# A two-layer gated transformer on one core: slot block with the value bias in a matmul, and the second attention's last heads reordered

## The edit

In the slot block the folded value bias `bvo` is accumulated on TensorE by a product with the identity, and ScalarE copies the slot values out. The value part of the attention weights is loaded into buffers of its own (`raw_v`), and its low part is computed at the start of the second attention. The second channel half of the key input's affine step goes to VectorE, and ScalarE's order is changed. In the second attention's last batch, units from 10 on follow a written-out order (`tail`): scores 14 and 15 are issued ahead, the 15th in `pK`; two normalizations go to VectorE; the heads 6 and 7 have buffers of their own; weight transpositions stand between the heads. The last batch's output bias is added to x earlier, the maximum is taken from centred rows times the row's factor, and the feed-forward scale is finished in this block, where the Silu table is loaded too.

```diff
@@ slots0
-            sp.dma_start(raw1[:, :, INNER:3 * INNER], a["L1_xattn_Wkv"]...)
+            sp.dma_start(raw1[:, :, INNER:2 * INNER], a["L1_xattn_Wkv"][:, 0:INNER]...)
+            for c in range(DC):
+                sp.dma_start(raw_v[c], a["L1_xattn_Wkv"][c * P:(c + 1) * P, INNER:2 * INNER]).then_inc(s["raw_v"], DMA)
...
+            def val_out(p):
+                act.wait_ge(s["val"], p + 1)
+                nc.scalar.copy(val[:, p, :], ps[:, p, 0:D]).then_inc(s["val_sb"], 1)
...  ScalarE's queue
             slots_out(0)
             sigmoid(2)
+            sigmoid(3)
             tanh(2)
+            val_out(0)
             slots_out(1)
-            sigmoid(3)
             tanh(3)
+            val_out(1)
             slots_out(2)
+            val_out(2)
             slots_out(3)
-            kv_affine(0)
-            kv_affine(1)
+            kv_affine()
+            kv_high(0)
+            val_out(3)
+            kv_high(1)
...  VectorE's queue
             new_slots(1)
-            low(4)
             candidate(3)
-            slot_values(0)
             new_slots(2)
-            low(5)
             residual(0)
             c_norm(1, of_x, "res", 1)
-            slot_values(1)
...
-            slot_values(2)
...
-            slot_values(3)
...
+            kv_affine()
             kv_low(0)
...  TensorE
             def project_out(p):
                 pe.wait_ge(s["snewT_sb"], p + 1)
+                nc.tensor.matmul(ps[:, p, 0:D], ident[:, :], bvo[:, :], start=True, stop=False)
                 for k in range(DC):
-                    last = nc.tensor.matmul(ps[:, p, 0:D], ..., start=(k == 0), stop=(k == DC - 1))
+                    last = nc.tensor.matmul(ps[:, p, 0:D], ..., start=False, stop=(k == DC - 1))
@@ attention1
+            sp.wait_ge(s["w_lo"], 2)
             (feed-forward weights are loaded)
...  VectorE, at the start
+            for half in range(2):
+                lo, hi = 2 * INNER + half * 512, 2 * INNER + (half + 1) * 512
+                for c in range(DC):
+                    last = nc.vector.tensor_tensor(w_lo[:, c, lo:hi], raw_v[c][...], w_hi[:, c, lo:hi].bitcast(F32), ALU.subtract)
+                last.then_inc(s["w_lo"], 1)
...  TensorE, last batch from unit 10 on
+            def tail():
+                scores(n + 12, g + 6, 12)
+                project_k(b, (B - 1) % 2, 7, (s["k_lo"], g + 7))
+                turn_probs(n + 11, 11)
+                project_q(b, (B - 1) % 2, 7)
+                out_project(b, 4)
+                scores(n + 13, g + 6, 13)
+                turn_probs(n + 12, 12)
+                scores(n + 14, g + 7, 14)
+                scores(n + 15, g + 7, 15, pK[:, :])
+                values(b, 5)
+                turn_probs(n + 13, 13)
+                turn_w(0)
+                turn_probs(n + 14, 14)
+                turn_w(1)
+                turn_probs(n + 15, 15, bank=pQ)
+                out_project(b, 5)
+                values(b, 6, *tail_hi)
+                values(b, 7, bank=pQ)
+                turn_d(0)
+                out_project(b, 6)
+                out_project(b, 7, *tail_oT)
+                turn_x3(b - 1, bank=pK)
+                turn_w(2)
+                turn_w(3)
+                turn_d(1)
+                turn_d(2)
+                pe.wait_ge(s["x3_sb"], b)
+                turn_x3(b, kvn)
+                pe.wait_ge(s["xspread"], 1)
+                nc.tensor.matmul(pK[:, 0:P], spread, ident[:, :], start=True, stop=True).then_inc(s["xrow"], 1)
...  ScalarE, the end of its tail
+                out_turned(g + 6, 6)
+                out_turned(g + 7, 7, tail_oT[0], pQ)
+                nc.scalar.activation(warm[:, :], clips[:, 0:1], ACT.Silu).then_inc(s["warm"], 1)
+                x3_out(b - 1, pK)
+                wt_out(2)
+                wt_out(3)
+                dT_out(1)
+                dT_out(2)
+                last_normed()
+                x3_out(b)
...  VectorE, the middle and end of its tail (bias_in(b) adds g * bo to x at unit 6)
+                divide(n + 14, 14)
+                normed(n + 14, 14)
+                divide(n + 15, 15)
+                normed(n + 15, 15)
...
+            def last_finish():
+                m = B - 1
+                dve.wait_ge(s["X"], m + 1)
+                nc.vector.scalar_tensor_tensor(out=tiles(x_sb, m), in0=flat(pX[:, :, :]), scalar=g_x, in1=tiles(x_sb, m), op0=ALU.mult, op1=ALU.add)
+                out_stats(m)
+                aggregate(m + 1, stats_o, moments_o, var_eps_o, "_o", TT)
+                for t in range(TT):
+                    last = nc.vector.tensor_scalar(ob[:, t, :], x_sb[:, TT * m + t, :], moments_o[:, t, 0:1], None, ALU.subtract)
+                last.then_inc(s["centred"], 1)
+                nc.vector.tensor_reduce(row_max[:, :], ob[:, :, :], AX_X, ALU.max, apply_absolute_value=True)
+                nc.vector.tensor_tensor(amax[:, m:m + TT], row_max[:, :], rstd_o[:, :], ALU.mult)
+                nc.vector.tensor_reduce(xmax[:, 0:1], amax[:, :], AX_X, ALU.max)
+                nc.vector.tensor_scalar(spread, ones_row[:, :], xmax[:, 0:1], None, ALU.mult)
+                dve.wait_ge(s["xrow"], 1)
+                nc.vector.tensor_reduce(xmax[:, 1:2], pK[:, 0:P], AX_X, ALU.max)
+                nc.vector.tensor_scalar(xscale[:, 0:1], xmax[:, 1:2], clips[:, 0:1], 1.0 / QMAX, ALU.mult, ALU.mult)
+                nc.vector.reciprocal(xscale[:, 1:2], xscale[:, 0:1])
@@ ffn1
-            (the Silu warm-up on ScalarE; xmax, spread, xscale and its reciprocal on VectorE; the spread's product on TensorE)
             nc.vector.tensor_scalar(x8[:, 0, 1, :], xT3[:, 1, 0:CH], xscale[:, 1:2], None, ALU.mult)
+            nc.vector.tensor_copy(xT[:, 0, :, :], x8[:, 0, :, :]).then_inc(s["xT_first"], 1)
             (gu_scale)
-            nc.vector.tensor_copy(xT[:, 0, :, :], x8[:, 0, :, :]).then_inc(s["xT_first"], 1)
```

More of the change, by code:

```diff
@@ L1144, in high @@
                     act.wait_ge(s["raw"], 2 * DMA)
-                if hi <= INNER:
+                if lo >= 2 * INNER:
+                    if i == 4:
+                        act.wait_ge(s["raw_v"], 2 * DMA)
+                    for c in range(DC):
+                        last = nc.scalar.copy(w1_hi[:, c, lo:hi], raw_v[c][:, lo - 2 * INNER:hi - 2 * INNER])
+                    last.then_inc(s["raw_hi"], 1)
+                elif hi <= INNER:
                     nc.scalar.mul(w1_hi[:, :, lo:hi], raw1[:, :, lo:hi], DH ** -0.5).then_inc(s["raw_hi"], 1)
@@ L1311, in c_apply, with kv_affine @@
                 last.then_inc(s[done], 1)
+            def kv_affine():
+                dve.wait_ge(s["kv"], 2)
+                dve.wait_ge(s["snew"], 2)
+                for side in range(2):
+                    last = nc.vector.tensor_scalar(kvf[:, 1, side * T:(side + 1) * T], ps[:, 4, side * T:(side + 1) * T], cols["gamma"][:, side, 1:2],
+                                                   cols["beta"][:, side, 1:2], ALU.mult, ALU.add)
+                last.then_inc(s["kvf1"], 1)
             def kv_low(c):
@@ L1792, in dT_out, with last_normed @@
                 nc.scalar.copy(dT[0:rows, i0:i1, :].rearrange("p i d -> p (i d)"), pT[0:rows, t % 2, :].bitcast(BF16)[:, 0:(i1 - i0) * D]).then_inc(s["dT_sb"], 1)
+            def last_normed():
+                act.wait_ge(s["centred"], 1)
+                act.wait_ge(s["rstd_o"], B)
+                for t in range(TT):
+                    last = nc.scalar.mul(kvn[:, t, :], ob[:, t, :], rstd_o[:, t:t + 1])
+                last.then_inc(s["xn3"], 1)
+            def tail():
+                b = B - 1
+                n, g = U1 * b, H1 * b
+                out_turned(g + 4, 4)
+                turned(n + 10, g + 5, 10)
+                exps(n + 12, 12)
+                k_high(b, 7)
+                turned(n + 11, g + 5, 11)
+                q_high(b, 7)
+                normed(n + 12, 12)
+                turned(n + 12, 0, 12, tail_hi[0])
+                exps(n + 13, 13)
+                normed(n + 13, 13)
+                exps(n + 14, 14)
+                exps(n + 15, 15, pK[:, :])
+                out_turned(g + 5, 5)
+                turned(n + 13, 0, 13, tail_hi[0])
+                turned(n + 14, g + 6, 14)
+                turned(n + 15, g + 6, 15, bank=pQ)
+                wt_out(0)
+                wt_out(1)
+                out_turned(g + 6, 6)
[8 more added lines that the diff above has]
+                x3_out(b)
             def batch(b, par, first, last):
                 for u in range(U1):
+                    if last and u == TAIL:
+                        tail()
+                        return
                     n, g = U1 * b + u, H1 * b + u // 2
@@ L2028, in others @@
                 if not first:
-                    finish(u, b - 1)
+                    finish(u + 2 if last and u > 2 else u, b - 1)
                 if not last:
@@ L2035, in others @@
                     down_whole()
+                if last and u == 6:
+                    bias_in(b)
```

(67 more changed lines are left out.)

179 lines of the change are left out of this document (90 added, 89 removed).

## What the kernel has to compute

```python
x = x + tanh(g_xattn[0]) * L0_xattn(layernorm(x), ctx, ctx)
x = x + tanh(g_ffn[0])   * L0_slots(layernorm(x))
x = x + tanh(g_xattn[1]) * L1_xattn(ctx, layernorm(x))
x = x + tanh(g_ffn[1])   * L1_ffn(layernorm(x))        # x: (8, 256, 256)

# L0_slots, the end: S_new is the GRU's output, 64 slots per pair of batches
slot_values = S_new @ wv.T + bv
out = einsum('bts,bsd->btd', alpha, slot_values) @ wo.T + bo
# L1_xattn: 8 heads of 128, keys are 256 media and 256 latent rows
q = ln @ Wq; k, v = split(concat([xn, ln]) @ Wkv)
out = softmax(q k^T / sqrt(128)) v;  return out @ Wo + bo
# L1_ffn: one scale for the whole of x, one per row of each weight
xq = fake_quant(x, sigmoid(clip_x) * max|x| / 127)
h  = fake_quant(silu(xq @ q(w_gate).T) * (xq @ q(w_up).T), ...)
return h @ q(w_down).T
```

## The kernel as it stood

| what | value |
|---|---|
| time, median of 3 runs | 870.87 us |
| the profiled execution's own time | 870.99 us |
| its span | 868.9 us |
| TensorE matmul busy | 800.8 us (92%) |
| VectorE busy | 660.6 us (76%) |
| ScalarE busy | 591.8 us (68%) |
| GpSimd busy | 129.3 us (15%) |
| mean granted TensorE clock | 0.973 |

### Profiler output for the unedited kernel

The page is one execution under the profiler, slowest core; times in us unless marked ns, Lnnn a source line. Parts: engine busy times, 40 slices in busy tenths (PEclk is TensorE's granted clock), DMA queues, the critical chain, the costliest instruction groups (busy, mean ns, idle before and its releaser), DMA issues. The chain is left out here.

```text
span 868.9 us, 15644 instructions
## 1 busy us (share of the span) xinstructions
PE 800.8 (92%) x5417; PEld 646.1 (74%) x5419; DVE 660.6 (76%) x1511; ACT 591.8 (68%) x1224; POOL 129.3 (15%) x234
## 2 busy tenths in 40 slices
PE   5799999997877999999999999999999999996767
PEld 5577777665545887888888888888888888885223
DVE  5688888885884878877876876876876876765587
ACT  4377767665625777777777777777777777775663
POOL 4333333320000001000000000000000000000546
PEclk9699999999989999999999999999999999999788
DMA  4734443305005000000000000000000000000002
GB/s 130 134 119 143 139 128 108 102 14 159 1 0 167 13 1 1 13 1 1 13 2 1 13 1 1 14 1 2 14 1 1 1 1 1 1 2 0 1 1 97
DMA packets 40301, 33.49 MB, mean 39 GB/s; under 512 B 12624, under 2 KB 38800, under 8 KB 39968
## 3 DMA queue, kind: packets, MB, share of 16 engines
q1 hardware_dynamic: 37728, 31.63, 12.4%
q0 software_dynamic: 2496, 0.87, 0.7%
HBM read 17.46 MB, written 2.10 MB: 23 GB/s over the span
## 5 line engine op out<-in xcount | busy, mean ns | idle before, releaser
L1923 DVE TENSOR_REDUCE c_neg_max<-c_pS 128x1 f32<-128x512 f32 x128 | 88.3, 690 | 62.8 <-PE c_pS L2178 60.7
L1754 ACT ACTIVATE c_probs<-c_pS,c_neg_max 128x512 f32<-128x512 f32 x128 | 88.1, 688 | 58.7 <-DVE c_neg_max L1923 58.7
L566 DVE TENSOR_REDUCE a_neg_max<-a_pS 128x2 f32<-128x512 f32 x128 | 82.4, 687 | 28.4 <-PE a_pS L813 27.8
L1772 ACT ACTIVATE c_probs<-c_probs,c_r_sum 128x512 f32<-128x512 f32 x128 | 92.5, 722 | 3.9 <-DVE c_r_sum L1929 2.7
L410 ACT ACTIVATE a_probsT<-a_pT 128x512 f32<-128x512 f32 x128 | 70.3, 609 | 25.7 <-PE a_pT L826 25.3
L1907 DVE TENSOR_TENSOR c_pT_lo<-c_pT,c_pT_hi 128x512 fp32r<-128x512 f32 x128 | 87.1, 681 | 0.0
L2139 PE MATMUL c_pK<-c_kv,w_hi 128*128 128x512 f32 x256 | 80.6, 396 | 4.6 <-PEq L1591 4.0
L2195 PE MATMUL c_pO<-c_pT_hi,c_v_hi 128*128 128x256 f32 x256 | 77.7, 304 | 4.2 <-DVE c_pT_lo L1907 4.2
L2165 PE MATMUL c_pK<-w_hi,c_kv 128*128 128x512 f32 x248 | 79.3, 401 | 1.9 <-DVE c_k_lo L1891 1.9
L2185 PE MATMUL c_pT<-ident,c_probs 128*128 128x128 f32 x512 | 76.6, 272 | 0.0
L2185 PEld LDWEIGHTS c_pT<-ident,c_probs 128*128 128x128 f32 x512 | 63.4, 140 | 17.3 <-ACT c_probs L1772 0.6
(11 more groups left out here) (399 smaller groups left out, 2044.0 us busy)
## 6 DMA issues: line engine op xcount, KB each, us to landing
a_q_stack<-w_hi SPq DMA_DIRECT2D x94, 64.0 KB, 2.6
a_k_stack<-w_hi SPq DMA_DIRECT2D x48, 64.0 KB, 2.6
c_kv<-w_hi SPq DMA_DIRECT2D x42, 64.0 KB, 2.6
s_ctx<-in_ctx_dram SPq DMA_DIRECT2D x8, 256.0 KB, 3.7
x_sb<-in_x_dram SPq DMA_DIRECT2D x8, 256.0 KB, 4.2
b_raw<-in_L_xattn_Wkv_dram SPq DMA_DIRECT2D x1, 2048.0 KB, 10.8
ctx_in<-in_ctx_dram SPq DMA_DIRECT2D x8, 256.0 KB, 2.7
out_dram<-x_sb SPq DMA_DIRECT2D x8, 256.0 KB, 2.1
```

The lines of the kernel that those rows point to most:

```text
L566: nc.vector.tensor_reduce(neg_max[:, r // 2 % 2, :, e, r % 2], pS[:, e, :, :], AX_X, ALU.max, negate=True).then_inc(s["max"], 1)
L1754: nc.scalar.activation(probs[:, u % 2, :], pS[:, u % 2, :], ACT.Exp, bias=neg_max[:, u % 4:u % 4 + 1], accum_out=sums[:, u % 4:u % 4 + 1]) ...
L1772: nc.scalar.mul(probs[:, u % 2, :], probs[:, u % 2, :], r_sum[:, u % 4:u % 4 + 1]).then_inc(s["probs"], 1)
L1923: nc.vector.tensor_reduce(neg_max[:, u % 4:u % 4 + 1], pS[:, u % 2, :], AX_X, ALU.max, negate=True).then_inc(s["max"], 1)
```

## On the chip

Faster: a run takes 1.2% less time than it did.

The changed kernel takes 860.82 us (median of 4 runs, 859.31 to 861.84); runs of the kernel before beside it had a median of 871.06 us. The ratio is 0.9883 with a 95% interval of 0.9869 to 0.9897, so the change takes off 9 to 11.4 us. The profiled execution took 859.31 us with a span of 857.2 us; it is the fastest of the four, and differences read from its trace add up to more than the medians show.

What follows compares the result with a forecast made beforehand. VectorE was taken to pace the slot block's end, and hand-overs between engines to hold TensorE in the attention's tail; 3.3 + 4 + 2.2 = 9.5 us off 870.87 us, less some slack for in-order queues, gave 862.0 us, range 858.8 to 865.5.

Steps and rivals of the forecast that it cites:

- three terms: Slot block's end 3.3 us, last projection 4 us, way to first feed-forward product 2.2 us: 9.5 us off 870.87 us.
- All three causes: VectorE's queue at the slot block's end; TensorE waiting for hand-overs in the last heads; bias, maximum and scale done earlier.
- mis-sized term: Slot block's end: VectorE sets the pace, nearly without a gap, and less work in its queue saves 3.0 to 3.5 us.
- VectorE's queue sets the end of the slot block: Slot block's end: two lows of 1.22 us and four additions leave VectorE's queue, one affine step joins; 3.0 to 3.5 us earlier.
- The lows cost nothing at the attention's start: Second attention's start: four subtractions, about 2.5 us, fit where VectorE stands idle for 4.54 us.
- The order of sigmoid, tanh and values lets the mixtures begin sooner: Slot block: this order lets mixtures begin sooner; no size of its own, within the 3.0 to 3.5 us.
- The heads' new order ends the last projection 4 us earlier: Last batch's attention: scores ahead, normalizations on VectorE, own buffers and weight turns fill TensorE's waits; about 4 us earlier.
- 2 to 2.5 us from the projection to the first product: Of 11.5 us from VectorE's bias to the first feed-forward product, earlier bias, maximum and scale save 2 to 2.5 us.
- The risk: New tail: ScalarE's queue delays last normalization, clock falls, tail takes 6 us more, slot block gives 3 us: 874 us; slower 0.04.

Runs made afterwards that it cites:

- the slot part alone: Slot block and moved weight lows as changed, attention's last units and feed-forward start as in the kernel before; 866.86 us, 0.9946 of the kernel before.
- the other part alone: Second attention's last units and feed-forward start as changed, slot block as in the kernel before; 865.87 us, 0.9929 of the kernel before.

## Afterwards

### Why the prediction was right

The forecast was 862.0 us, by three terms: 3.0 to 3.5 us from the end of the slot block, 4 us from the attention's last heads, 2 to 2.5 us from the way to the first feed-forward product. Measured are 860.82 us, 10.2 us less than before, and in the profiled executions the terms are 4.15 us (3.83 with the attention's start), 4.98 us and 2.70 us. All three causes were right, and each term was sized somewhat small against these traces. Together they are 11.8 us in the traces, of which that after is the fastest of its four executions. The forecast had 9.5, and the medians' 10.2 lie between: that the number came out closer than its terms is in part luck. By time alone, the slot part took off 0.54% (4.7 us, forecast 3.3) and the other part 0.71% (6.2 us, forecast 6.2); at intervals of 0.2% these sizes aren't told apart from the forecast.

The main cause of the gain is that TensorE no longer waits for the other engines' queues. From the thirteenth scores to the last output projection its pauses fell from 5.15 to 0.16 us, and that stretch from 21.54 to 16.33 us. At the end of the slot block VectorE's queue waits 1.36 us less and has 2.79 us less besides: two weight lows (subtractions for the low parts of the value weights) and four bias additions are gone, an affine step of 0.99 us is added (the forecast had some 0.7). The two halves add up: the slot part alone measured 0.9946 of the time before, the other part alone 0.9929, both together 0.9883.

- *VectorE's queue sets the end of the slot block.* Right. This end is read from the bias sum to the last low part of the key input. With the two weight lows put back into that queue, it grew by 3.38 us and the kernel took 864.00 us; with the bias additions put back it grew by 3.16 us, and the kernel took 863.39 us (which time alone doesn't resolve). In these traces each is above the work's own length (2.44 us, and about 1.4 us). That was the mis-sized term: the forecast counted little but VectorE's work, and said that it ran nearly without a gap, while it waited 4.33 of 37.19 us. Its longest wait, 1.39 us for ScalarE's high part of the key input, is 0.17 us after the change; moving half of the affine step to VectorE was not tried alone. The queue is served in order, so in the kernel with the additions put back one addition behind norm statistics and two residuals kept TensorE idle for 3.05 us, and after it four products took 2.07 us instead of 1.13, because the granted clock had fallen to its lower level (1.2 of 2.4 GHz). The Trainium skill, "TensorE: Matmul & The Clock Gate", Part 1 (The HAM clock gate), has these two levels, the lower as the default that activity releases; this pair of times, near 2 to 1, agrees with the levels.
- *The lows cost nothing at the attention's start.* Right. Their four subtractions end at 263.44 us, and VectorE then still waits 1.07 us for the first key. The stretch before the first key low is 0.32 us longer than before, but not by the lows: with them put back into the slot block it took the same 4.86 us. The room is partly the lower clock's: in the kernel with unread products at this change of blocks, where the first products ran at the full clock, the first key low followed the subtractions without a wait.
- *The order of sigmoid, tanh and values lets the mixtures begin sooner.* Right: with the fourth pair's sigmoid put back to its later place VectorE waited 1.46 us for it and the stretch grew by 1.56 us.
- *The heads' new order ends the last projection 4 us earlier.* Right, 4.98 us. Two of its parts were measured by taking each back alone: in one trace each, the projection ended 1.60 us later without the scores issued ahead and 1.41 us later without the two normalizations on VectorE. The weight turns between the heads cost nothing there (moved behind the projection, they didn't let it end earlier). The heads' own buffers were not tried alone.
- *2 to 2.5 us from the projection to the first product.* Right in kind, 2.70 us measured. With bias, maximum and scale done the old way, but the heads in the new order, this stretch took 12.39 us instead of 8.85, so these parts together are worth 3.54 us there. Before the change it was 11.55 us: the new order puts the transposition of the batch before behind the projection, which holds the bias back by 0.51 us, and the last transposition ran at the lower clock. Bias, maximum and scale were not tried one by one.
- *The risk: ScalarE's queue holds up the last normalization and the clock falls.* It is there in a small form: the last normalization starts the moment ScalarE has copied the last weights, and the feed-forward block starts at the low clock as it did before. With 1.40 us of copies more behind the projection that normalization came 1.46 us later. The change had put them ahead, so the risk didn't come true.

### What to carry to other kernels

Read which engine's queue the others wait for at the end of a stage, and move work from that queue into a pause of the same engine elsewhere: here 2.4 us of subtractions (the low parts of weights) vanished into a wait of 4.54 us. In an in-order queue a short operation that others wait for belongs in front of long ones that nobody waits for: here an addition of 0.41 us behind others kept TensorE idle for 3.05 us. Where TensorE must pause before a stage of products, unread products in the pause are worth a try: at two changes of blocks they brought the granted clock of the first 5 us from 0.62 and 0.74 to 1.00, and the kernel with them at both, and some in the feed-forward block's middle, took 855.24 us, 0.9818 of the time before.

### What the runs showed of the hardware that was not expected

The granted clock makes the same code take different times. The old slot block took 37.19 us in one kernel and 39.50 us in another, with the clock at 0.50 for 6.8 and 10.2 us of it. The changed feed-forward block took 57.49 to 60.01 us in kernels that leave it alone; with unread products around the pause before it, it took 56.28 us. Eleven executions of one and the same kernel, that before the change, lie between 869.54 and 876.84 us in one set, with mean granted clocks of 0.978 to 0.964. So a stretch that a change doesn't touch can differ by some 2 us, and a single profiled execution doesn't settle a difference of that size where TensorE pauses.

What TensorE did before a fall: in the kernel with the lows put back, it stood idle for 1.58 us and then 1.60 us with 1.06 us of work between, and the eight products behind took 2.09 us instead of 1.14, at a granted clock of 0.50. In the changed kernel the same eight followed pauses of 0.61 and 1.60 us and ran at full pace.

The table load for Silu took 1.28 us. It runs beside the last output projections now, and ran beside VectorE's scale before, so moving it is no part of the gain that any run shows.
